# Slot pairs between the quarters of the next batch, and gate logits with the gate's weights held still

### What does this kernel compute?

```python
x = x + attention(layernorm(x))          # 16 heads, causal, values scaled by a per-token gate
z = layernorm(x).reshape(-1, 256)
scores = sigmoid(z @ gate_w.T)           # 8 experts; two of them chosen per token, by groups
h = silu(einsum('td,efd->tef', z, w1)) * einsum('td,efd->tef', z, w3)
y = einsum('tef,edf,te->td', h, w2, ew)  # ew: weights of the two chosen experts, else 0
shared = silu(z @ shared_gate_w.T) * (z @ shared_up_w.T) @ shared_down_w.T
out = x + y + shared
```

### What does the change do?

- The gate's logits: before, `x2h`/`x2l` stood as weights and 8 columns of the gate moved past, 12 matmuls in a quarter. Now the gate's 8 columns stand and 256 tokens move past, 6 matmuls; the result lies as 8 rows of 256, ScalarE takes its tanh into `logits_t` (`CI`), TensorE turns it back in two transposes (`CJ`), and ScalarE copies it to `th` (`RT`). The wait for the previous batch's routing moves from the matmuls to this copy.
- Units in a quarter: before, one unit was one expert block for both 128-token tiles, 12 up matmuls of 256 columns. Now it is two blocks for one token tile, 6 matmuls of 512 columns. The slot pairs keep 12 matmuls of 256.
- The order: of a batch's 12 pairs, 5 come ahead of the next batch's first quarter, then 1, 2, 1 and 3 behind its four quarters. For the second last batch it is 8 ahead and 4 behind the first quarter. The two buffers alternate in that common order. Due times of pairs now run from 0.72 T over one T (before 0.58 T to 1.05 T), counted from the start of the next batch's attention; mixing follows.
- The scatters stand 1500 ns apart in the plan instead of 3000.

```diff
+def later_pairs(n, q):
+    if n == B - 1:
+        return (range(8, SLOT_PAIRS), (), (), ())[q]
+    return ((5,), (6, 7), (8,), range(9, SLOT_PAIRS))[q]
+def early_pairs(n):
+    return () if n == B - 1 else range(8 if n == B - 2 else 5)
+LOOKS = []
+for n in range(B):
+    for q in range(QS):
+        LOOKS.append((n, q))
+        LOOKS += [(n - 1, QS + u) for u in later_pairs(n, q)] if n else []
+    LOOKS += [(n, QS + u) for u in early_pairs(n)]
...
-SCATTER_APART = 3000
+SCATTER_APART = 1500
...
-    SHARE_FROM, SHARE_TO, PAIRS_TO, MIX_TO = 0.12, 0.5, 1.05, 1.2
+    SHARE_FROM, SHARE_TO, PAIRS_FROM, PAIRS_LONG, MIX_LONG = 0.12, 0.5, 0.72, 1.0, 0.15
...
-        add("PE", ("CG", n, q), 1400, pre + 14000, low + [("RO", n - 1, ROUTE_OPS - 1)], 1, FULL)
-        add("ACT", ("RT", n, q), 200, pre + 14000, [("CG", n, q)], frees=(("CG", n, q), None))
+        add("PE", ("CG", n, q), 750, pre + 14000, low, 1, FULL)
+        add("ACT", ("CI", n, q), 390, pre + 14000, [("CG", n, q), ("CJ",) + prev])
+        add("PE", ("CJ", n, q), 250, pre + 15000, [("CI", n, q)], 0, FULL)
+        add("ACT", ("RT", n, q), 200, pre + 15000, [("CJ", n, q), ("RO", n - 1, ROUTE_OPS - 1)], frees=(("CG", n, q), None))
...
-            ready = [("RO", n, r - 1)] if r else [("RT", n, QS - 1)]
+            ready = [("RO", n, r - 1)] if r else [("RT", n, QS - 1), ("GY", n - 2, TILES - 1), ("CM", n - 2, TILES - 1)]
...
-        begin = at(n + 1) + T * SHARE_TO + 20000
-        step = (at(n + 1) + T * PAIRS_TO - begin) / SLOT_PAIRS
+        begin, step = at(n + 1) + T * PAIRS_FROM, T * PAIRS_LONG / SLOT_PAIRS
+        if n == B - 2:
+            begin, step = at(n + 2) - T * 0.25, T * 0.3 / SLOT_PAIRS
...
-                for i in range(QT):
-                    ts = slice(i * P, (i + 1) * P)
-                    for k in range(KE):
-                        for t, (xx, w) in enumerate(((x2h, gw_hi), (x2h, gw_lo), (x2l, gw_hi))):
-                            last = mm(bank(item)[:, i * EXPERTS:(i + 1) * EXPERTS], xx[:, buf, k, ts], w[:, k, :],
+                for k in range(KE):
+                    for t, (xx, w) in enumerate(((x2h, gw_hi), (x2h, gw_lo), (x2l, gw_hi))):
+                        last = mm(bank(item)[0:EXPERTS, 0:Q], w[:, k, :], xx[:, buf, k, :],
...
-                for t in range(QT):
-                    cs = ... slice(block_of(u) * 2 * F, (block_of(u) + 1) * 2 * F)
+                    work = [(u % QT, slice(first_block(u) * 2 * F, (first_block(u) + 2) * 2 * F), slice(0, 4 * F))]
```

More of the change, by code:

```diff
@@ L75, with look_of, last_unit @@
 DENSE_OPS = 19
-UNITS = QS * SHARED + SLOT_PAIRS
-LOOKS = QS + SLOT_PAIRS
 def quarter_units(n):
     return SHARED + EXPERTS if n == B - 1 else SHARED
+def later_pairs(n, q):
[10 more added lines that the diff above has]
+    LOOKS += [(n, QS + u) for u in early_pairs(n)]
+LOOK_NO = {look: y for y, look in enumerate(LOOKS)}
+UNITS = [(n, k, u) if k < QS else (n, QS, k - QS) for n, k in LOOKS for u in range(quarter_units(n) if k < QS else 1)]
+UNIT_NO = {unit: z for z, unit in enumerate(UNITS)}
+def look_of(n, q, u=0):
+    return LOOK_NO[n, q if q < QS else QS + u]
+def last_unit(look):
+    n, k = LOOKS[look]
+    return (n, k, quarter_units(n) - 1) if k < QS else (n, QS, k - QS)
 def step_parts(s):
@@ L333, in attention @@
             add("SP", ("SO", n, g, c), ISSUE, due + 4000, [("OE", n, g, c)], lands=6000)
[L335 to L338, removed]
     def look_end(y):
-        n, k = divmod(y, LOOKS)
-        return ("EU", n, k, quarter_units(n) - 1) if k < QS else ("EU", n, QS, k - QS)
+        if y < 0:
+            return []
+        n, k = LOOKS[y]
+        return [("EU",) + last_unit(y)] + ([("CG", n, k)] if k < QS else [])
     def expert(n, q, u, due, ready, last_of_bank=True):
-        z = n * UNITS + (q * quarter_units(n) + u if q < QS else QS * SHARED + u)
-        two = unit_at(z - 2)
+        z = UNIT_NO[n, q, u]
+        two = UNITS[z - 2] if z > 1 else ()
         free = [("ED",) + two] if z > 1 else []
@@ L382, in quarter @@
         add("POOL", ("CK", n, q), 1200, pre + 9000, [("CD", n, q)])
-        y = n * LOOKS + q
+        y = look_of(n, q)
         for i in range(QT):
@@ L412, in routing, with pair @@
                 spaced=(("SX", n, i - 1), SCATTER_APART))
-    def pairs(n):
-        begin = at(n + 1) + T * SHARE_TO + 20000
-        step = (at(n + 1) + T * PAIRS_TO - begin) / SLOT_PAIRS
[L417 to L430, removed]
+    def pair(n, u):
+        begin, step = at(n + 1) + T * PAIRS_FROM, T * PAIRS_LONG / SLOT_PAIRS
+        if n == B - 2:
+            begin, step = at(n + 2) - T * 0.25, T * 0.3 / SLOT_PAIRS
+        k = n * SLOT_PAIRS + u
+        due = begin + u * step
+        back = divmod(k - 2, SLOT_PAIRS)
+        y = look_of(n, QS, u)
+        add("SP", ("XL", n, u), ISSUE, due - 6000, [("SX", n, 2 * TILES - 1), ("XT",) + back], lands=3500)
+        add("PE", ("XT", n, u), 500, due - 2000, [("XL", n, u)] + look_end(y - 2), 1, FULL)
+        add("ACT", ("XH", n, u), 600, due - 2000, [("XT", n, u)])
+        add("DVE", ("XO", n, u), 690, due - 2000, [("XH", n, u)], frees=(("XT", n, u), None))
+        expert(n, QS, u, due, [("XO", n, u), ("RO", n, TILE_OP)])
+        add("ACT", ("YC", n, u), 600, due + 3500, [("ED", n, QS, u)] + ([("YS",) + divmod(k - 1, SLOT_PAIRS)] if k else []),
+            frees=(("ED", n, QS, u), None))
+        add("SP", ("YS", n, u), ISSUE, due + 3500, [("YC", n, u)], lands=3000)
@@ L431, in pairs, with mix @@
+    def mix(n):
+        begin = at(n + 1) + T * (PAIRS_FROM + PAIRS_LONG) if n < B - 2 else at(n + 2) + T * 0.1
         for t in range(TILES):
-            due = begin + (at(n + 1) + T * MIX_TO - begin) * t / TILES
+            due = begin + 8000 + T * MIX_LONG * t / TILES
             k = n * TILES + t
@@ L449, in rest @@
             quarter(n, q)
+            for u in later_pairs(n, q) if n else ():
+                pair(n - 1, u)
+        if n:
+            mix(n - 1)
         if n < B - 1:
             routing(n)
-            pairs(n)
+        for u in early_pairs(n):
+            pair(n, u)
     for n in range(B):
@@ L502, in build @@
         w2_lo = sb("w2_lo", [P, BLOCKS * E], F32R)
-        gw = sb("gw", [P, KE, EXPERTS])
+        logits_t = sb("logits_t", [P, Q])
+        gw = logits_t[:, 0:KE * EXPERTS].rearrange("p (k e) -> p k e", e=EXPERTS)
         gw_hi = sb("gw_hi", [P, KE, EXPERTS], F32R)
@@ L617, in build @@
             sem(n) for n in ("c_norm", "cw_full", "c_stat", "c_aggr", "c_var", "c_rstd", "c_xn"))
-        ct_full, c_hi, cg_full, route, px_full = (sem(n) for n in ("ct_full", "c_hi", "cg_full", "route", "px_full"))
+        ct_full, c_hi, cg_full, cg_tanh, cj_full, route, px_full = (sem(n) for n in ("ct_full", "c_hi", "cg_full", "cg_tanh", "cj_full", "route", "px_full"))
         eu_full, e_tanh, e_gate, ht_full, h_high, ed_full = (
@@ L1010, in split_ffn @@
                     pool.wait_ge(gw_split, 1)
-                    nc.gpsimd.tensor_tensor(gw_lo[:], gw[:], gw_hi[:], ALU.subtract).then_inc(gw_split, 1)
+                    nc.gpsimd.tensor_tensor(gw_lo[:], gw, gw_hi[:], ALU.subtract).then_inc(gw_split, 1)
                 pool.wait_ge(wf_hi, i + 1)
@@ L1122, in copy_hi @@
                 act.wait_ge(ct_full, k * QT + i + 1)
-                if n * LOOKS + q >= 2:
-                    act.wait_ge(eu_full, units_before(n * LOOKS + q - 1))
-                nc.scalar.copy(x2h[:, q % 2, :, i * P:(i + 1) * P], bank(("CT", n, q, i))[:, 0:KE * P].rearrange(
+                y = look_of(n, q)
+                if y >= 2:
+                    act.wait_ge(eu_full, UNIT_NO[last_unit(y - 2)] + 1)
+                nc.scalar.copy(x2h[:, y % 2, :, i * P:(i + 1) * P], bank(("CT", n, q, i))[:, 0:KE * P].rearrange(
                     "p (k s) -> p k s", k=KE)).then_inc(c_hi, 1)
@@ L1129, in slots_hi, with route_rows @@
                 act.wait_ge(xt_full, n * SLOT_PAIRS + u + 1)
-                act.wait_ge(eu_full, units_before(n * LOOKS + QS + u - 1))
-                nc.scalar.copy(x2h[:, u % 2, :, :], bank(("XT", n, u)).rearrange("p (k s) -> p k s", k=KE)).then_inc(xs_hi, 1)
+                y = look_of(n, QS, u)
+                act.wait_ge(eu_full, UNIT_NO[last_unit(y - 2)] + 1)
+                nc.scalar.copy(x2h[:, y % 2, :, :], bank(("XT", n, u)).rearrange("p (k s) -> p k s", k=KE)).then_inc(xs_hi, 1)
             def route_tanh(item, n, q):
-                act.wait_ge(cg_full, n * QS + q + 1)
+                k = n * QS + q
+                act.wait_ge(cg_full, k + 1)
+                if k == 0:
+                    act.wait_ge(gw_split, 2)
+                else:
+                    act.wait_ge(cj_full, k)
+                nc.scalar.activation(logits_t[0:EXPERTS, :], bank(("CG", n, q))[0:EXPERTS, 0:Q], ACT.Tanh, scale=0.5
+                                     ).then_inc(cg_tanh, 1)
+            def route_rows(item, n, q):
+                act.wait_ge(cj_full, n * QS + q + 1)
```

(77 more changed lines are left out.)

13 lines of the change are left out of this document (4 added, 9 removed).

### What does the profiler show before the change?

The page is one execution under the profiler, slowest core; times in us unless marked ns, Lnnn a source line. Parts: engine busy times, 40 slices in busy tenths (PEclk is TensorE's granted clock), DMA queues, the critical chain, the costliest instruction groups (busy, mean ns, idle before and its releaser), DMA issues.

```text
span 2069.1 us, 40824 instructions
## 1 busy us (share of the span) xinstructions
PE 1803.4 (87%) x13642; PEld 1131.9 (55%) x13642; DVE 1305.5 (63%) x2546; ACT 1101.2 (53%) x1822; POOL 768.2 (37%) x1110
## 2 busy tenths in 40 slices
PE   3599899889889899989989888898989889887988
PEld 1244346438454475545755365544756465644888
DVE  1377667765558655776568756586567755582556
ACT  1446755564556546565555745557555555555432
POOL 4412422351533415344171614526153523514050
PEclk8689799879889888998999899997999898899999
DMA  7545434444434434345444544444543344513230
GB/s 237 167 110 145 120 106 102 121 137 138 132 106 141 146 119 138 101 142 168 148 144 110 155 136 125 142 121 122 160 139 113 113 140 127 146 47 113 93 115 11
DMA packets 194886, 263.75 MB, mean 127 GB/s; under 512 B 19712, under 2 KB 129408, under 8 KB 194688
## 3 DMA queue, kind: packets, MB, share of 16 engines
q1 hardware_dynamic: 183936, 231.77, 38.5%
q0 software_dynamic: 10752, 29.37, 4.9%
HBM read 134.13 MB, written 126.35 MB: 126 GB/s over the span
## 4 chain that ended last, share of the span: by engine, by line
PE 57%; DMA 13%; issue 7%; ACT 7%; DVE 6%; POOL 5%; SPq 5%; POOLq 0%; ACTq 0%; DVEq 0%
PE ps_all L1694 11%; PE ps_all L1602 11%; PE ps_all L1550 7%; PE ps_all L1582 6%; PE ps_all L1717 5%; DMA qk_s<-ql 5%; PE ps_all L1534 4%; ACT probs L1108 4%; DVE mx L1251 3%; PE ps_all L1520 3%; PE ps_all L1610 2%; DMA ys_s<-ysb 2%; PE ps_all L1635 2%; PE ps_all L1657 2%; DMA xs<-xs_s 2%
## 5 line engine op out<-in xcount | busy, mean ns | idle before, releaser
L1251 DVE TENSOR_REDUCE mx<-ps_all 128x2 f32<-128x1024 f32 (+2 forms) x640 | 621.6, 1004 | 161.1 <-PE ps_all L1557 83.5
L1108 ACT ACTIVATE probs<-ps_all 128x1024 f32<-128x1024 f32 x576 | 572.2, 1025 | 266.0 <-PE ps_all L1582 263.4
L1602 PE MATMUL ps_all<-probs,vaug 128*32 128x512 f32 (+3 forms) x3072 | 355.0, 560 | 40.9 <-POOL probs L955 29.0
L1550 PE MATMUL ps_all<-k_st,q_st 48*128 48x512 f32 (+3 forms) x1536 | 324.1, 448 | 63.8 <-ACT probs L1108 25.8
L955 POOL TENSOR_SCALAR_AFFINE_SELECT probs<-probs 128x512 f32<-128x512 f32 x256 | 161.5, 645 | 448.6 <-ACT probs L1108 447.5
L1582 PE MATMUL ps_all<-q_st,k_st 49*128 49x512 f32 (+3 forms) x1536 | 277.9, 418 | 45.6 <-ACT probs L1108 22.6
L1550 PEld LDWEIGHTS ps_all<-k_st,q_st 48*128 48x128 f32 x1536 | 167.7, 208 | 205.6 <-issue 96.5
L1582 PEld LDWEIGHTS ps_all<-q_st,k_st 49*128 49x128 f32 x1536 | 141.6, 201 | 191.9 <-issue 94.2
L1694 PE MATMUL ps_all<-w_hi,x2h 128*128 128x256 f32 (+1 forms) x720 | 219.6, 305 | 17.3 <-issue 6.5
L1694 PE MATMUL ps_all<-w_lo,x2h 128*128 128x256 f32 (+1 forms) x720 | 208.3, 289 | 0.0
L1694 PE MATMUL ps_all<-w_hi,x2l 128*128 128x256 f32 (+1 forms) x720 | 207.9, 289 | 0.0
(11 more groups left out here) (162 smaller groups left out, 3019.1 us busy)
## 6 DMA issues: line engine op xcount, KB each, us to landing
qk_s<-qh SPq DMA_DIRECT2D x128, 256.0 KB
q_st<-qk_s SPq DMA_DIRECT2D x128, 192.0 KB, 3.9
k_st<-qk_s SPq DMA_DIRECT2D x128, 192.0 KB, 4.7
xs<-xs_s SPq DMA_DIRECT2D x84, 256.0 KB, 3.0
ys_s<-ysb SPq DMA_DIRECT2D x84, 256.0 KB, 2.2
qk_s<-ql SPq DMA_DIRECT2D x64, 256.0 KB
o_s<-o_sb SPq DMA_DIRECT2D x64, 256.0 KB, 3.4
xa<-in_x SPq DMA_DIRECT2D x32, 256.0 KB, 3.2
```

The costliest lines, as they stand in the source:

```text
L1108: nc.scalar.activation(to, of, ACT.Exp, scale=DH ** -0.5).then_inc(freed[release[item][0]], 1)
L1251: last = nc.vector.tensor_reduce(to[:, :, p, qt % QPC], both[:, :, at:at + keys], X_AXIS, ALU.max)
L1550: last = mm(bank(item, j)[:, to:to + keys], q_st[r, q_half(n, g, c), p, qt % QPC * P:(qt % QPC + 1) * P], k_st[r, k_half(n, g, kc), p, 0:k ...
L1602: last = mm(bank(first)[32 * h:32 * h + 32, q0 - c * CHUNK:], vaug[:, kt, g, h * VW:h * VW + 32], probs[:, s % 2, h, at:at + cols], start= ...
```

### How long did it take before?

| | before |
|---|---|
| time, median of 3 runs | 2066.9 us (2061.66 to 2075.08) |
| the profiled execution's own time | 2071.16 us |
| its span in the trace | 2069.1 us |
| PE (TensorE matmul) busy | 1803.4 us, 87% |
| PEld (weight load, beside PE) busy | 1131.9 us, 55% |
| DVE (VectorE) busy | 1305.5 us, 63% |
| ACT (ScalarE) busy | 1101.2 us, 53% |
| POOL (GpSimd) busy | 768.2 us, 37% |
| mean granted TensorE clock | 0.898 of full speed |
| chain that ended last | PE 57%, DMA 13%, issue 7%, ACT 7%, DVE 6% |

### What was predicted before the run?

TensorE, busy 87% of the span, was taken to bound the kernel. Savings of 13 (logits), 3 (units), 35 (scatter gap) and 8.5 us (tail), together 60, less some 5, gave 2012 us, between 1965 and 2060 us.

### Faster or slower?

Run time went down by 5.5%.

The changed kernel takes 1952.9 us against 2066.8 us, both medians of 10 runs: a ratio of 0.945 with an interval of 0.942 to 0.948, or 114 us less. The profiled execution has a span of 1958.0 us, 111 us less.

What follows compares the result with a forecast made beforehand.

Steps and rivals of the forecast that it cites:

- The place: Scatter stretch of each of seven batches: TensorE's idleness and low clock, 118 us at most, a third counted, 35 us.
- The closer scatters: Scatters of one batch: at half the spacing they take about 24 us less, by estimate.
- The logits: Gate matmuls in each of 32 quarters: six at 0.70 us plus turns replace twelve at 1.23 us, saving 13 us.
- The units: Up projections of the quarters: same columns stream, at most some 0.05 us saved in each of 96 units, 3 us.
- The longer way of the logits through ScalarE: Path from the gate's logits through ScalarE: some 5 us lost, taken off the savings.
- The tail: From 1880 to 1900 us: TensorE's 8.5 us of idleness, with the last pairs waiting for their scatter, goes.
- The way to the other side: Late quarter holds up later pairs: 5 us more in each of seven batches, about 2086 us; slower by over 1%: 0.09.

### Why the prediction had the right direction and half the size

The prediction expected 2012 us, 55 us less than before; the kernel takes 1952.9 us, 114 us less.

**The main cause.** The pairs of a batch, which used to be done in one bunch ahead of the next batch's quarters, are now spread over a whole period, some of them left over for the time in which the next batch is routed and scattered. With this order alone put back, and the closer scatters and the new matmuls kept, the kernel took 2032.0 us instead of 1952.9: the order is worth 79 of the 114 us. The closer scatters are its partner: with the wider spacing put back alone the kernel took 2009.6 us. With the wider spacing on both sides (and the new matmuls) the order was worth only 37 us, 2046.9 to 2009.6, so about 42 of its 79 us need the closer scatters too. The new forms of logits and units add nothing that can be measured to the two: without them it took 1955.8 us.

**How the order saves time.** The distance from batch to batch falls from 243.3 to 224.0 us, 116 us over six periods. It is not work that went away: TensorE's busy time multiplied by its mean granted clock lies between 1605 and 1628 us in all eight kernels, 1619 before and 1612 after, while their spans differ by 111 us. What changes is idle time, 41 us less, and the clock, which rises from 0.898 to 0.930: 1619.5/0.898 - 1619.5/0.930 = 62 us. The remaining 8 us are the work itself. This is bookkeeping with a mean clock, not an experiment on the clock: none was made that kept the order and changed the clock alone.

Before, the pairs' matmuls stand in a bunch behind the scatters. In the stretch of the scatters TensorE has no expert matmul at all, only attention and projections; from 1140 to 1200 us these waited 6.0 us for ScalarE's probabilities and 5.2 us for VectorE's maxima. In one period of the kernel before, none of 48 slot turns fell in the 54 us of the scatters, at a clock of 0.87, and 40 of them in the next 46 us. With the new order, two pairs left over from the batch before fall into five of the seven scatter stretches.

What this gave back in the scatter stretches is clock and not idle time. Compared with the kernel that has only the old order put back, TensorE's idle time in the seven stretches is no smaller (31 us there, 36 us with the new order), but what the low clock costs in them (busy time times what is missing to full speed) falls from 55 to 16 us. Between the stretches it is mostly idle time that falls, from 110 to 77 us, while the clock's cost goes from 62 to 54 us. The changed kernel holds a comparison of its own: its first scatter stretch has no batch before it, no expert matmul, and a clock of 0.74; the next five have 24 up-projection matmuls each and 0.90 to 1.00. Over all seven stretches, the three kernels with pairs left over have a mean clock of 0.88 to 0.91 there, the five without 0.75 to 0.81. It is no strict rule: the last stretch has no up projection, only 12 matmuls of a down projection, and 0.97.

When the pairs still alternated with the quarters but none was left over for the scatters, the slot loads of a batch lay within 69 us instead of 166, the clock was 0.905, and the kernel took 2060.7 us. So alternation alone brought nothing here. This run shortened the due times and moved the mixing along with them, and it was 29 us slower than the whole old order, so it doesn't part the filling of the scatter stretch from the spread over the period. The low clock without pairs speaks for the filling, the idle time outside the stretches for the spread; no run did the one without the other, so their shares stay open.

The clock's side of it: when the changed kernel had its wider scatters, TensorE was busy for 24.5 of 40 us ahead of a stretch in which the granted clock was 0.51, close to the lower of its two levels (1.2 of 2.4 GHz); in the next 20 us, with expert work, it was 0.98. "TensorE: Matmul & The Clock Gate" of the Trainium skill, in Part 1 on the clock gate, has it that "the default state is throttled, and activity releases the throttle"; these rows agree. Being busy was not enough in this case, though: with the old order put back, TensorE was busy for 36.5 of 40 us of one batch's scatters at a clock of 0.72 and 0.77.

**Step by step.**

- The place was right: the stretch of the scatters, with TensorE idle there and its clock between 0.76 and 0.88. The term was mis-sized, and this is the step that failed. The prediction bounded it by 6.8 us of idleness and 10 us of clock in each batch, 118 us for seven, and counted a third, 35 us, because most was expected to be given back where attention itself waits on ScalarE. The bound itself was right: all seven stretches together held 59 us of idleness and 60 us lost to the clock. But 67 us of it came back, not 35 (23 us of idleness, 44 us of clock), and between these stretches, for which the prediction had no term, another 44 us (27 us of idleness, 17 us of clock). The period shrank by 19.3 us, 116 us over six.
- The closer scatters were taken to shorten their stretch by about 24 us. They did: 29.6 us from first to last start instead of 53.5 in one batch, and 21.5 us less on the mean of seven.
- The logits were to save 0.4 us in each of 32 quarters, 13 us. In the last quarter's chain six matmuls take 0.86 us and the turns 0.22 us, together 0.15 us less than the 1.23 us of before; 32 times that is 5 us. The mis-sized terms: the six matmuls were taken at 0.70 us and the turns at 0.15 us.
- The units were to save 3 us at most, because the same columns stream (its 0.05 us in each of 96 units would be 4.8 us). 6 matmuls of 512 columns take 1.40 us, as 12 of 256 did. Both forms together were worth 20 us on the old order and 3 us, within the scatter of the runs, on the new one. On the old order with closer scatters the time was 10 us higher with them, but those two intervals overlap. Half the weight loads of these units are gone, but on this chain the units took no less time for it.
- The longer way of the logits through ScalarE was to cost 5 us. No wait shows it: VectorE waited for the logits for 9.0 us in all before, and for 1.9 us after.
- The tail was to become 8.5 us shorter, since the last pairs would no longer wait for their scatter. Counted from the seventh batch's first scatter it became 7.5 us longer: 217.1 to 224.6 us. With the old order put back it was 201.4 us, so the new order costs 23 us there and gives back 88 us in the six periods (238.6 against 224.0 us). TensorE's idle time in the tail stayed (32.7 us before, 33.8 us after). This term had the wrong sign.
- The way to the other side, a late quarter that holds up the pairs behind it in the common order of buffers, did not show: the period fell.

### What carries over to other kernels?

When a plan threads several kinds of work through one engine, look at when the independent work is run, not only at how much there is: work that can wait should reach into the stretches in which the engine waits or runs at a low clock; here that paid over a whole period. Before the change the scatter stretches cost TensorE as much by the clock (60 us) as by idle time (59 us), although it was busy for most of them, and it was mostly the clock that came back. So the clock belongs in the bound, stretch by stretch, and the busy share alone doesn't show it. A part of a change that is worth 20 us on one plan may be worth nothing on another, so parts are tried on the plan that is kept.

### What did the runs show of the hardware?

- Busy time times mean granted clock was the same within 1.4% (1605 to 1628 us) in eight kernels with spans from 1958 to 2069 us. TensorE was busy for 87% of the span before, and yet it was no floor: of 1803.4 us busy, the clock's loss was 1803.4 x (1 - 0.898) = 184 us.
- Halving the weight loads of an up projection (12 of 256 columns to 6 of 512) left its 1.40 us as they were. "Perfetto Trace Analysis" of the Trainium skill, under Identifying the Most-Contended Engine, advises to judge how close TensorE is to its limit by MFU (the arithmetic done as a share of the peak) and the share of weight loads, not by matmul busy time. Of the two this profile has the weight loads, and here they don't rank the kernels: their busy time is 1107.7 us with the old forms and 1048.2 us with the new ones, while the two kernels differ by 3 us.
